# The projection stage of a two-layer attention kernel: bf16 parts cut straight from PSUM, stores on two queues, their waits moved into attention

## The edit

It cuts the head out of PSUM on ACT (head replaces plain, and the fp32 copy goes), and subtracts it from PSUM on DVE, so Q's scale moves into its bias and weights, which DVE scales once. There are eight part buffers. Each part of a tile is stored by itself: the head by ACT, the middle and low part by SP; the end of the block no longer waits for the stores, and SP and ACT do so at the start of attention. The first loads of attention are issued by SP, ahead of the stores of tile 12. The parts lie in DRAM by head, so that load_qk takes three pieces of 48, 32 and 16 partitions for each of q and k, 7 DMAs in layer 0 and 6 in layer 1. K cuts move among DVE's statistics and normalisations; PE does the first half of V ahead of the turns, and two Q projections between the turns; Q's tiles go by feature half first. ACT runs a Sqrt at its start and an Exp at its end on one column, ahead of the ones that count.

```diff
-Q_PARTS = [0, 1, 2, 0, 1, 0]
-K_PARTS = [0, 0, 0, 1, 1, 2]
-KS = DH * len(Q_PARTS)
+RUNS = [(0, 3), (3, 2), (5, 1)]
+KS = DH * 6
+PARTS = 8
+STORED = 48 * (4 * B // PARTS)
...
 def load_qk(eng, at, dram, per_head_bias, hg, b):
...
-    for s in range(len(Q_PARTS)):
-        for which, part, dst in ((0, Q_PARTS[s], at.qs), (1, K_PARTS[s], at.ks)):
-            src = dram.qk[which, part, :, b * S:(b + 1) * S].rearrange("(g j d) t -> g d j t", j=HG, d=DH)
-            eng.dma_start(dst[s * DH:(s + 1) * DH, b % 2, :, :],
-                          src[bass.ds(hg, 1), :, :, :].rearrange("g d j t -> (g d) j t")
+    for start, count in RUNS:
+        rows = slice(start * DH, (start + count) * DH)
+        for which, dst, first in ((0, at.qs, 3 - count), (1, at.ks, 0)):
+            src = dram.qk[which, :, first:first + count, :, b * S:(b + 1) * S].rearrange(
+                "(g j) s d t -> g (s d) j t", j=HG)
+            eng.dma_start(dst[rows, b % 2, :, :], src[bass.ds(hg, 1)].rearrange("g p j t -> (g p) j t")
...
-    stored = [sem(tag + f"stored{i}") for i in range(4)]
+    stored = [sem(tag + f"stored{i}") for i in range(PARTS)]
+    at.stored = stored
...
     def place(n):
...
-        return 1 - n // NK, n % DC, n // DC % B
+        if n < NK:
+            return 1, n % DC, n // DC
+        return 0, n % NK // B, n % B
...
+    def part_rows(n, part):
...
+        which, mo, b = place(n)
+        return dram.qk[which, mo * H // 2:(mo + 1) * H // 2, part if which else 2 - part, :, b * S:(b + 1) * S]
...
         @block.sync
...
             for n in range(NT):
-                which, mo, b = place(n)
+                if n == NK + B:
+                    sp.wait_ge(stored[0], 48 * (NK // PARTS + 1))
+                    if layer == 0:
+                        sp.wait_ge(mask_stored, 16)
+                        sp.wait_ge(consts, 3)
+                    load_qk(sp, at, dram, layer == 0, 0, 0)
+                sp.wait_ge(mid_done, n + 1)
+                sp.dma_start(part_rows(n, 1), sb.parts[:, n % PARTS, 1, :]).then_inc(stored[n % PARTS], 16)
...
-                sp.dma_start(dram.qk[which, :, mo * P:(mo + 1) * P, b * S:(b + 1) * S].rearrange("s p t -> p s t"),
-                             sb.parts[:, n % 4, :, :]).then_inc(stored[n % 4], 16)
-            for i in range(4):
-                sp.wait_ge(stored[i], 16 * (NT // 4))
+                sp.dma_start(part_rows(n, 2), sb.parts[:, n % PARTS, 2, :]).then_inc(stored[n % PARTS], 16)
...
         @block.gpsimd
...
             for n in range(NT):
...
-                nc.gpsimd.tensor_tensor(sb.parts[:, n % 4, 2, :], sb.rest[:, n % 4, :], sb.parts[:, n % 4, 1, :],
+                if n >= PARTS:
+                    pool.wait_ge(stored[n % PARTS], 48 * (n // PARTS))
+                nc.gpsimd.tensor_tensor(sb.parts[:, n % PARTS, 2, :], sb.rest[:, n % 4, :], sb.parts[:, n % PARTS, 1, :],
...
         @block.tensor
...
-                if v < 4:
-                    pe.wait_ge(xT_kept, 3 + v // 2)
-                else:
-                    pe.wait_ge(v_copied, v - 3)
+                if v >= NV // 2:
+                    pe.wait_ge(xT_kept, 3 + (v - NV // 2) // 2)
...
+                else:
+                    pe.wait_ge(v_copied, 2 * g + 2)
...
-                    pe.wait_ge(plain_done, n - 3)
+                    pe.wait_ge(rest_done, n - 3)
...
-            pe.wait_ge(consts, 2)
-            for g in range(B):
-                turn(g)
...
-            pe.wait_ge(ld.q, 32)
-            for n in range(NK, NT):
+            pe.wait_ge(consts, 2)
+            turn(0)
+            turn(1)
+            pe.wait_ge(q_scaled, 2)
+            project(NK)
+            project(NK + 1)
+            turn(2)
+            turn(3)
+            for n in range(NK + 2, NT):
...
-            def plain(n):
+                act.wait_ge(consts, 2)
+            nc.scalar.activation(sb.warm[:, 0:1], sb.ident[:, 0:1], ACT.Sqrt)
...
+            def head(n):
...
-                if n >= 4:
-                    act.wait_ge(rest_done, n - 3)
-                nc.scalar.activation(sb.plain[:, n % 4, :], sb.ps[:, n % 4, :], ACT.Identity,
-                                     bias=w.bqk[:, which, mo:mo + 1],
-                                     scale=1.0 if which else SCALE).then_inc(plain_done, 1)
...
-            act.wait_ge(ld.k, 32)
-            for n in range(4):
-                plain(n)
-            act.wait_ge(var_ready, 1)
-            nc.scalar.activation(sb.std[:, :], sb.rstd[:, :], ACT.Sqrt).then_inc(std_ready, 1)
-            for g in range(B):
+                if n >= PARTS:
+                    act.wait_ge(stored[n % PARTS], 48 * (n // PARTS))
+                nc.scalar.activation(sb.parts[:, n % PARTS, 0, :], sb.ps[:, n % 4, :], ACT.Identity,
+                                     bias=w.bqk[:, which, mo:mo + 1]).then_inc(head_done, 1)
+                act.wait_ge(head_done, n + 1)
+                act.dma_start(part_rows(n, 0), sb.parts[:, n % PARTS, 0, :]).then_inc(stored[n % PARTS], 16)
...
+            def keep_x(g):
...
+            act.wait_ge(ld.k, 32)
+            for n in range(4):
+                head(n)
+            act.wait_ge(var_ready, 1)
+            nc.scalar.activation(sb.std[:, :], sb.rstd[:, :], ACT.Sqrt).then_inc(std_ready, 1)
...
-                plain(n)
-            act.wait_ge(bq_scaled, 1)
-            for n in range(NK, NT):
-                plain(n)
...
-            act.wait_ge(stored[0], 16 * (NK // 4 + 1))
-            if layer == 0:
-                act.wait_ge(mask_stored, 16)
-                act.wait_ge(consts, 3)
-            load_qk(act, at, dram, layer == 0, 0, 0)
+                head(n)
+            keep_x(0)
+            keep_x(1)
+            head(NK)
+            head(NK + 1)
+            keep_x(2)
+            keep_x(3)
+            for n in range(NK + 2, NT):
+                head(n)
+            nc.scalar.activation(sb.warm[:, 1:2], sb.ident[:, 0:1], ACT.Exp)
...
         @block.vector
...
             def cut_parts(n):
...
-                dve.wait_ge(plain_done, n + 1)
-                if n >= 4:
-                    dve.wait_ge(stored[n % 4], 16 * (n // 4))
-                nc.vector.tensor_copy(sb.parts[:, n % 4, 0, :], sb.plain[:, n % 4, :]).then_inc(head_done, 1)
+                which, mo, b = place(n)
...
-                nc.vector.tensor_tensor(sb.rest[:, n % 4, :], sb.plain[:, n % 4, :], sb.parts[:, n % 4, 0, :],
-                                        ALU.subtract).then_inc(rest_done, 1)
+                nc.vector.scalar_tensor_tensor(sb.rest[:, n % 4, :], sb.ps[:, n % 4, :], w.bqk[:, which, mo:mo + 1],
+                                               sb.parts[:, n % PARTS, 0, :], ALU.add, ALU.subtract).then_inc(rest_done, 1)
...
-                nc.vector.tensor_copy(sb.parts[:, n % 4, 1, :], sb.rest[:, n % 4, :]).then_inc(mid_done, 1)
+                if n >= PARTS:
+                    dve.wait_ge(stored[n % PARTS], 48 * (n // PARTS))
+                nc.vector.tensor_copy(sb.parts[:, n % PARTS, 1, :], sb.rest[:, n % 4, :]).then_inc(mid_done, 1)
...
             def keep_v(v):
...
-            for t in range(TT):
-                if layer == 0 and t % QT == 0:
-                    dve.wait_ge(ld.x[t // QT], 16)
-                nc.vector.bn_stats(sb.stats[:, t, :], sb.x[:, t, :]).then_inc(stats_done, 1)
+            def statistics(b):
+                if layer == 0:
+                    dve.wait_ge(ld.x[b], 16)
+                for t in range(QT * b, QT * b + QT):
+                    nc.vector.bn_stats(sb.stats[:, t, :], sb.x[:, t, :]).then_inc(stats_done, 1)
...
+            def normalise(b):
+                for t in range(QT * b, QT * b + QT):
+                    nc.vector.tensor_scalar(sb.tok[:, t, :], sb.x[:, t, :], sb.mv[:, t, 0:1], sb.rstd[:, t:t + 1],
+                                            ALU.subtract, ALU.mult).then_inc(norm_done, 1)
...
+            late = 0 if layer == 0 else 2
+            for b in range(B):
+                if b >= late:
+                    cut_parts(b - late)
+                statistics(b)
+            for n in range(B - late, 4):
+                cut_parts(n)
...
+            dve.wait_ge(ld.q, 32)
+            nc.vector.tensor_scalar(w.bqk[:, 0, :], w.bqk[:, 0, :], SCALE, None, ALU.mult).then_inc(q_scaled, 1)
+            nc.vector.tensor_scalar(w.qk[:, 0, :, :], w.qk[:, 0, :, :], SCALE, None, ALU.mult).then_inc(q_scaled, 1)
...
-            for t in range(TT):
-                nc.vector.tensor_scalar(sb.tok[:, t, :], sb.x[:, t, :], sb.mv[:, t, 0:1], sb.rstd[:, t:t + 1],
-                                        ALU.subtract, ALU.mult).then_inc(norm_done, 1)
...
-            dve.wait_ge(ld.q, 32)
-            nc.vector.tensor_scalar(w.bqk[:, 0, :], w.bqk[:, 0, :], SCALE, None, ALU.mult).then_inc(bq_scaled, 1)
-            for n in range(NT):
+            normalise(0)
+            cut_parts(4)
+            keep_v(0)
+            keep_v(1)
+            normalise(1)
+            cut_parts(5)
```

(28 more changed lines are left out.)

## The computation

```
x = x + tanh(g_xattn[0]) * attention0(layernorm(x), ctx, ctx, padding mask, relative bias)
x = x + tanh(g_ffn[0])   * routed_ffn(layernorm(x))
x = x + tanh(g_xattn[1]) * attention1(layernorm(x), ctx, ctx, mask)
x = x + tanh(g_ffn[1])   * mixture_of_experts(layernorm(x))

attention: q = x Wq + bq; k = ctx Wk + bk; v = ctx Wv + bv, in 16 heads of depth 16
           softmax(q k / 4 + bias or mask) v, then Wo and bo
```

## The kernel as it stood

| | |
|---|---|
| time, median of 3 runs | 1088.52 us (1088.29 to 1088.56) |
| the profiled execution's own time | 1088.95 us |
| its span in the trace | 1087.2 us |
| PE busy | 968.3 us (89%) |
| DVE busy | 606.0 us (56%) |
| ACT busy | 480.5 us (44%) |
| POOL busy | 565.0 us (52%) |

### Profiler output for the unedited kernel

The page is one execution under the profiler, slowest core; times in us unless marked ns, Lnnn a source line. Parts: engine busy times, 40 slices in busy tenths (PEclk is TensorE's granted clock), DMA queues, the critical chain, the costliest instruction groups (busy, mean ns, idle before and its releaser), DMA issues. The chain is left out here.

```text
span 1087.2 us, 21523 instructions
## 1 busy us (share of the span) xinstructions
PE 968.3 (89%) x7727; PEld 553.1 (51%) x7728; DVE 606.0 (56%) x1728; ACT 480.5 (44%) x656; POOL 565.0 (52%) x566
## 2 busy tenths in 40 slices
PE   6948999999988989769999999999929999999936
PEld 3624444444474545434444444684516677777514
DVE  4987888888570117988888888354402122222115
ACT  2327777777642103247777777522100222222100
POOL 1458999999638302479999999500560000000650
PEclk9969999999998998979999999969969999999977
DMA  8382727272002511552323231209130112111222
GB/s 280 131 227 71 203 72 208 67 210 65 2 20 96 170 55 40 177 151 61 108 61 108 60 109 31 81 4 316 68 106 5 50 58 66 59 63 49 87 77 78
DMA packets 90389, 107.35 MB, mean 99 GB/s; under 512 B 12848, under 2 KB 72632, under 8 KB 90296
## 3 DMA queue, kind: packets, MB, share of 16 engines
q1 hardware_dynamic: 82448, 88.54, 27.0%
q0 software_dynamic: 4416, 13.64, 3.8%
q10 hardware_dynamic: 3432, 3.94, 1.3%
HBM read 76.84 MB, written 29.23 MB: 98 GB/s over the span
## 5 line engine op out<-in xcount | busy, mean ns | idle before, releaser
L556 ACT ACTIVATE pT<-ps 128x1024 f32<-128x1024 f32 x256 | 248.3, 1022 | 91.3 <-PE ps L430 91.0
L594 POOL TENSOR_TENSOR xT<-nmax,xT 128x512 f32<-128x512 f32 x192 | 195.5, 1040 | 18.6 <-DVE nmax L498 18.3
L594 POOL TENSOR_TENSOR s<-nmax,s 128x512 f32<-128x512 f32 x192 | 196.1, 1039 | 14.6 <-DVE nmax L498 10.6
L498 DVE CUSTOM_DVE_ANT_0 s<-ps,bias 128x512 f32<-128x512 f32 x256 | 166.0, 689 | 43.7 <-PE ps L417 42.4
L417 PE MATMUL ps<-ks,qs 97*128 97x512 bf16 (+1 forms) x512 | 162.5, 398 | 31.0 <-PEq L133 26.2
L498 DVE CUSTOM_DVE_ANT_0 xT<-ps,bias 128x512 f32<-128x512 f32 x256 | 166.3, 689 | 39.1 <-PE ps L417 35.6
L445 PE MATMUL ps<-pT,vq 128*32 128x512 f32 x1024 | 135.1, 604 | 2.3
L1072 POOL DMA_INDIRECT tok<-slots_out,slot x16 | 15.2, 949 | 206.0 <-DMA slots_out<-y 201.4
L1090 PE MATMUL ps<-xT,sgu 128*128 128x512 f32 (+1 forms) x192 | 90.3, 626 | 24.4 <-DVE h L1343 20.1
L417 PEld LDWEIGHTS ps<-ks,qs 97*128 97x128 bf16 (+1 forms) x512 | 30.9, 98 | 151.0 <-issue 73.9
L1139 PE MATMUL ps<-gu,xgT 128*128 x312 | 98.9, 460 | 0.7 <-ACT xgT L1222 0.7
(11 more groups left out here) (157 smaller groups left out, 1259.3 us busy)
## 6 DMA issues: line engine op xcount, KB each, us to landing
bias<-in_bias SPq DMA_DIRECT2D x16, 1024.0 KB, 8.2
qk_scratch<-parts SPq DMA_DIRECT2D x32, 384.0 KB, 2.5
qs<-qk_scratch SPq DMA_DIRECT2D x180, 64.0 KB, 2.8
ks<-qk_scratch SPq DMA_DIRECT2D x180, 64.0 KB, 2.9
gu<-in_gate_up SPq DMA_DIRECT2D x8, 704.0 KB, 9.6
slots_in<-zeros POOLq DMA_DIRECT2D x4, 1280.0 KB, 6.5
xg<-slots_in SPq DMA_DIRECT2D x39, 128.0 KB, 2.0
slots_out<-y SPq DMA_DIRECT2D x39, 128.0 KB, 1.7
```

What stands on the lines that cost most here:

```text
L498: nc.vector.tensor_tensor_reduce(at.s[m % 4][:, qt, :], sb.ps[:, ring_bank(tile_place[u - 1 + hg * 64]), :], at.bias[:, j if per_head_bias ...
L556: nc.scalar.activation(at.pT[:, slot(m // HG, m % HG), 2 * half:2 * half + 2, :], sb.ps[:, 2 + 2 * half:4 + 2 * half, :], ACT.Exp).then_in ...
L594: nc.gpsimd.tensor_tensor(s, at.nmax[:, m % 4, qt:qt + 1].to_broadcast([P, S]), s, ALU.subtract).then_inc(pool_less_max, 1)
```

## Expected

A late-starting DVE and POOL chain was taken to bound the projection stages. Savings of 11.7 us in layer 0, 10.9 in layer 1 and 4.4 at attention's start, together 27.0, gave 1061.5 us, range 1053 to 1073.

## Timing with the edit

New time over old: 0.9748, so faster.

Before: 1088.54 us (median of 10 runs). After: 1062.52 us (10 runs, 1055.93 to 1066.41). The ratio is 0.9748, 95% interval 0.972 to 0.9775. The forecast was 1061.5. That the median after came within 1 us of it is partly luck: its ten runs spread over 10.5 us. The profiled run took 1065.82 us (span 1064.1), 23.1 us less than the profiled run of before; the medians differ by 26.0, the forecast said 27.0, and the pair of profiles, which can be taken apart, is 3.9 short of it.

The account below looks back on a forecast made before the run.

Parts of the forecast that it names:

- The cut: Projection stage: the period per cut falls from 2.35 to 1.51 us, so PE bounds the Q projections at 1.74 each.
- the first rival: Projection stage: DVE and POOL stay the bound, cuts stay at 2.35, costing 4.9 us a layer, 1071.3 us; chance 0.2.
- The order and the end of the stage: Projection stage: the new order adds 0.7 us of PE waits; 1.1 us in all remain after the last V tile.
- The added waits: Projection stage: PE's wait on DVE and the store issues at 0.46 us each on ACT and SP cost nothing.
- The landing: Stage end into attention: the stores' landing is covered by V; without that cover up to 2.2 us a layer come back.
- the second rival: Start of attention: ACT waits out the landing of SP's late last stores, 2.2 us a layer, 1065.9 us; chance 0.1.
- ACT idle until the stores land: Sign of a wrong prediction: at attention's start ACT does nothing until the stores have landed; no size given.
- attention's start: First turns of attention: 3.0 us from layer 0's faster loads plus 0.7 per layer from a higher clock, 4.4 together.
- the first turn at 1.22: Sign of a right prediction: attention's first turn of 32 takes 1.22 us instead of 1.97, at 2.4 GHz.
- no DMA wait near the fifth head: Sign of a right prediction: layer 0's 2.62 us PE stall for the second batch row's loads is gone.
- the 0.7 for one turn: Start of attention: one turn at the high clock instead of the low one saves 0.7 us per layer.
- The slower rival: Q and second V half: PE's waits on DVE drop its clock to 1.2 GHz, 1107.9 us; chance 0.03.

Follow-up runs that it names:

- Run 6: Changed kernel with the old cut (ACT copies fp32, DVE casts the head and subtracts in SBUF) and all stores issued by SP; 1071.74 us, ratio 0.9841.
- run 5: Changed kernel with the heads' stores issued by SP too, none by ACT; 1064.31 us, ratio 0.9767.
- run 4: Changed kernel with q and k loaded in twelve pieces of 16 partitions instead of six of 48, 32 and 16; 1070.68 us, ratio 0.9817.
- run 2: Changed kernel with attention's waits for the stores cut to what each step needs; 1067.13 us, ratio 0.9777.
- run 9: The changed kernel itself, measured again on another chip; 1063.70 us, ratio 0.9782.
- run 10: Changed kernel plus dummy transposes in PE's gaps, 2, 3 and 2 ahead of attention's first three turns; 1061.28 us, ratio 0.9763.
- run 1: Changed kernel plus dummy transposes in PE's gaps, 8, 6 and 4 ahead of attention's first three turns; 1065.65 us, ratio 0.9758.

## Afterwards

### Why the prediction came out as it did

- **The cut** was right: 1.52 for a forecast period of 1.51, the subtraction at 0.74 to 0.75 beside POOL, six Q projections in 10.57 (1.76 each, forecast 1.74). Run 6 prices it at 3.0 to 3.8 a layer at the first scores, on top of run 5; the 4.9 of the first rival was for PE waiting on DVE, which run 6 does not make it do.
- **The order and the end of the stage** were right in size: V's second half starts 0.91 later in layer 0 (51.13 against 50.22), where 0.7 was booked, and 1.21 of idle time is left, where 0.62 + 0.45 were.
- **The added waits**: a store's issue takes 0.58 on ACT and 0.57 on SP, not 0.46. ACT still had room; SP, done at 57.95, was only half a microsecond from being the bound, as runs 4 and 5 show. The prediction had it covered by all of V's 7.07.
- **The landing** did move into attention, as the second rival said: ACT idle until the stores land, which the prediction names as a sign that it is wrong, is in the trace (8.31 us). No cost of it shows: without that wait nothing came sooner (run 2).
- **The step that failed is attention's start**, booked at 3.0 + 0.7 + 0.7. Layer 0's 3.7 were 1.66 (1.1 in run 9), and layer 1's 0.7 were -0.29 (0.20 in run 9). So two of the signs that it names for being right are missing, the first turn at 1.22 (it took 1.97) and no DMA wait near the fifth head (0.64). Two things were wrong. The load was taken to be late because of its pieces' width; run 2 shows that it moves only when the 2 MB of bias ahead of it are through, and run 4 that in layer 0 narrow pieces of the new layout move as fast as wide ones. And PE's 1.1 us of idle time was taken to keep the clock up; it fell behind it, where PE has thin work. Even so, the 0.7 for one turn was not to be had in layer 1: with every turn at 1.22 the fourth comes 0.2 sooner than before (15.75 against 15.95), as one slow turn is hidden under ACT's subtraction (runs 9 and 10). In layer 0 the wait for the load came between, and what the clock alone is worth there stays open. The prediction did not ask of these two terms what PE would wait for next.
- **The slower rival**: the clock stayed at 1.00 in the whole Q and V stretch.

The estimate from the Trainium skill, SBUF — State Buffer, section "Door 1: The DMA port swizzle", a gain near 2 instead of 3.0, came nearer than the term that was taken. The runs do not show its reason at work: pieces of 16 partitions, several of them in flight at once, moved in layer 0 at 133 to 140 GB/s in the kernel before and at 156 to 198 in run 4, where the page measures 104.

### What to carry to other kernels

Where an engine's SBUF-only work queues behind POOL, reading PSUM directly can take it out of that queue: look in the trace for an instruction of the same kind beside POOL. When a stall ends in a DMA, add up what stands ahead of that transfer before pricing its shape. And a faster engine is worth at its next wait only: name that wait before booking the gain.

### What the runs showed of the hardware

- Stores of 128 KB to DRAM, 1 KB a row, run at about 190 GB/s with a DMA share of about 0.55, by one queue or two (changed kernel, run 5).
- Loads of q and k in pieces of 16 partitions, most of them issued while 2 MB ahead of them were still moving, ran at 133 to 140 GB/s from one DRAM layout and at 156 to 198 from another, the engines' share at 1.1 to 1.2 in both (before, run 4; layer 0). With nothing ahead they ran at about 140 from either, at a share of 0.43 to 0.54, and pieces of 48, 32 and 16 partitions at 180, at 1.11 (layer 1).
- The clock fell from 2.4 to 1.2 GHz behind two steps, from 58 to 62, that hold an idle time of 1.2 us and in which PE was busy for 0.79 and 1.05 of 2 us. With transposes of the identity in PE's gaps (runs 1 and 10), busy for 1.55 and 2.00 of 2 us in the same steps, it stayed at 2.4 there.
